# Rotating q and k with tokens on the partitions, in one transformer block with routed experts

**Profiler page.** One profiled execution on the slowest core, in us unless ns is written; L12 is line 12 of the kernel. 1 busy time (PEld: TensorE's weight loads), 2 busy tenths in 40 slices (PEclk: granted clock), 3 DMA queues, 4 the chain that ended last, 5 costly groups with the idle time before them and its releaser, 6 DMA issues.

```text
span 292.0 us, 8265 instructions
## 1 busy us (share of the span) xinstructions
PE 213.9 (73%) x2113; PEld 187.5 (64%) x2114; DVE 229.2 (78%) x983; ACT 165.7 (57%) x481; POOL 174.8 (60%) x169
## 2 busy tenths in 40 slices
PE   0778875888888888653028999999999999995000
PEld 0557764677777677542026989898998989994000
DVE  4338999999999999977936879788787878889052
ACT  3225764666666666655407777776777777863000
POOL 6001165776776677787500777777777778777500
PEclk9999999999999999955558999999999999999555
DMA  7999001111111111111723564444334343272199
GB/s 219 290 350 294 9 20 39 40 37 37 47 37 37 46 40 43 44 48 47 192 45 57 86 110 102 105 99 109 86 94 97 89 94 86 62 264 108 47 290 282
DMA packets 49829, 30.87 MB, mean 106 GB/s; under 512 B 35369, under 2 KB 42930, under 8 KB 49810
## 3 DMA queue, kind: packets, MB, share of 16 engines
q1 hardware_dynamic: 40608, 18.94, 25.9%
q0 software_dynamic: 4544, 9.48, 10.0%
q10 hardware_dynamic: 4658, 2.23, 2.6%
HBM read 11.90 MB, written 13.61 MB: 87 GB/s over the span
## 4 chain that ended last, share of the span: by engine, by line
issue 29%; DVE 28%; POOL 16%; PE 10%; DMA 10%; ACT 3%; POOLq 1%; SPq 1%; DVEq 1%; ACTq 0%
POOL ybuf L1292 13%; DVE st L650 4%; DVE rope_a L711 4%; DMA ybuf<-ys,dest 3%; DVE rope_b L711 3%; DMA slots<-rows,slot 2%; DVE nmax L726 2%; DMA wf<-ybuf 2%; POOL slots L1261 2%; DVE x_sb L741 2%; DVE rows L751 1%; DVE topi L782 1%; DVE qkT L720 1%; POOL rstd L1248 1%; PE bank L612 1%
## 5 line engine op out<-in xcount | busy, mean ns | idle before, releaser
L1292 POOL DMA_INDIRECT ybuf<-ys,dest x78 | 88.4, 1133 | 42.5 <-issue 23.9
L1204 ACT ACTIVATE hid<-bank,b1c 128x256 f32<-128x256 f32 x156 | 61.2, 475 | 39.9 <-PE bank L614 39.2
L1261 POOL DMA_INDIRECT slots<-rows,slot x64 | 64.3, 1005 | 25.1 <-issue 20.1
L632 PE MATMUL bank<-whl,hhl 128*128 x312 | 57.9, 220 | 0.0
L633 PE MATMUL bank<-whl,hhl 128*128 x312 | 57.6, 219 | 0.0
L631 PE MATMUL bank<-whl,hhl 128*128 x312 | 57.5, 220 | 0.0
L612 PE MATMUL bank<-xtT,whl 128*128 128x256 f16 x156 | 43.3, 278 | 14.5 <-DMA xtT<-slots 13.0
L1038 DVE SCALAR_TENSOR_TENSOR hhl<-hid,hhl 128x1024 f16<-128x1024 f32 x39 | 47.8, 1226 | 1.3
L613 PE MATMUL bank<-xtT,whl 128*128 128x256 f16 x156 | 43.3, 277 | 0.0
L614 PE MATMUL bank<-xtT,whl 128*128 128x256 f16 x156 | 43.3, 277 | 0.0
L1036 DVE TENSOR_SCALAR hhl<-hid 128x1024 f16<-128x1024 f32 x39 | 27.1, 696 | 19.8 <-ACT hid L1204 19.1
(11 more groups left out here) (139 smaller groups left out, 475.3 us busy)
## 6 DMA issues: line engine op xcount, KB each, us to landing
wf<-w SPq DMA_DIRECT2D x1, 2048.0 KB, 9.6
wf<-ybuf SPq DMA_DIRECT2D x4, 512.0 KB, 6.0
wf<-ybuf SPq DMA_DIRECT2D x8, 256.0 KB, 5.4
out<-x_sb ACTq DMA_DIRECT2D x8, 256.0 KB, 4.7
ybuf<-ys,dest POOLq DMA_INDIRECT x78
slots<-padt SPq DMA_DIRECT2D x8, 133.0 KB, 3.7
slots<-rows,slot POOLq DMA_INDIRECT x64
slots<-padt SPq DMA_DIRECT2D x1, 931.0 KB, 6.0
```

What stands on the lines that cost most here:

```text
L632: nc.tensor.matmul(ps, hh, lo, start=False, stop=False)
L1204: op = nc.scalar.activation(hid[:, c % 2, k, :], ps_h[c % 2][k], ACT.Gelu, bias=b1c[:, bass.ds(e, 1), k], scale=1.0 / (XS * WS))
L1261: nc.gpsimd.indirect_dma_start(slots, bass.IndirectOffsetOnAxis(slot[:, par, a, k:k + 1], 0), rows[:, par, a, :], None).then_inc(scat[par] ...
L1292: nc.gpsimd.indirect_dma_start(ybuf, bass.IndirectOffsetOnAxis(dest[:, c % EU, a:a + 1], 0), ys[:, c % 3, a, :], None).then_inc(st_y[c % E ...
```

**Old kernel.**

- time, median of 3 runs: 296.17 us (295.01 to 296.75)
- profiled execution: 293.97 us, its span 292.0 us
- busy share of the span: DVE 78%, PE 73%, POOL 60%, ACT 57%
- first projection, first scores: start at 9.36 us, 18.42 us
- one step in the middle (first exponential to first exponential): 98.51 to 105.14: 6.63 us
- rotation operations of one batch: start at 105.98, 106.38, 106.77 and 107.16 us
- attend of one batch on TensorE: 107.60 to 108.43 us

**Task.**

```python
def rope_rotate(x):
    ...
    xp = x.reshape(x.shape[:-1] + (C // 2, 2))
    x_rot = jnp.stack((-xp[..., 1], xp[..., 0]), axis=-1).reshape(x.shape)
    return x * cos + x_rot * sin
...
    Q = rope_rotate(x @ Wq + bq)
    K = rope_rotate(x @ Wk + bk)
    V = x @ Wv + bv
    A = jnp.einsum('btc,bsc->bts', Q, K) / jnp.sqrt(jnp.float32(C))
    A = jnp.where(causal, A, -jnp.inf)
    P = jax.nn.softmax(A, axis=-1)
    out = jnp.einsum('bts,bsc->btc', P, V)
    return out @ Wo + bo
...
    x = x + _L0_attn_ref(_layernorm(x, axis=-1), ...)
    x = x + _L0_ffn_ref(_layernorm(x, axis=-1), ...)
```

**Modification.** q and k are now projected together with tokens on the partitions, in 256 columns for each half of the batch, from unswapped weights; the bias comes as a matrix multiplication ahead, as it already did for the values. The rotation reads the pairs in reversed order from PSUM. The sum then has channels on the free axis, so four transposes on TensorE and one copy on ScalarE bring it back to the layout that the scores need. On TensorE the order is new: the transposes of q and k of c-1 come ahead of the transposes of c, the scores of c-1 stand in front of the projection of c as before, and the value projection of c follows the q/k projection in the same step (before it came one step later). On ScalarE the value copy is now the last work of step c. The bias rows are split into three parts before the first projection.

```diff
-        ps_q = bank[1][:, :]
-        ps_k = bank[2][:, :]
-        ps_v = bank[3][:, 0:SEQ].rearrange("p (a c) -> p a c", a=NT)
+        ps_qk = bank[1][:, :].rearrange("p (a c) -> p a c", a=NT)
+        ps_qk_swapped = ps_qk.rearrange("p a (c two) -> p a c two", two=2)[:, :, :, ::-1]
+        ps_v = bank[2][:, 0:SEQ].rearrange("p (a c) -> p a c", a=NT)
+        ps_qkT = bank[3][:, :]
...
-            def project(i, c, ps, first, done, read):
+            def project(i, c, ps, read, lo, hi, done):
 
                 q, par = AU * i + c, c % 2
                 if isinstance(i, int) and c == 0:
-                    pe.wait_ge(ld_wqk, 32)
+                    pe.wait_ge(ld_wqk, 16)
+                    pe.wait_ge(ld_cb, 16)
+                    pe.wait_ge(wvo_ok, 2)
+                    pe.wait_ge(brow_ok, 8)
                 pe.wait_ge(xnT_ok, q + 1)
                 if not isinstance(i, int) or c >= 1:
                     pe.wait_ge(read, q)
+                for a in range(NT):
+                    nc.tensor.matmul(ps[:, a, :], ones_b, brow_b[:, lo:hi], start=True, stop=False)
+                    mm = nc.tensor.matmul(ps[:, a, :], xnT[:, par, a * P:(a + 1) * P], wqkv_sb[:, lo:hi],
+                                          start=False, stop=True)
+                mm.then_inc(done, 1)
+
+            def transpose_qk(i, c):
+
+                q, par = AU * i + c, c % 2
+                pe.wait_ge(qk_ok, q + 1)
+                if not isinstance(i, int) or c >= 1:
+                    pe.wait_ge(qkT_ok, q)
                 for n in range(2):
-                    mm = nc.tensor.matmul(ps[:, n * SEQ:(n + 1) * SEQ], wqk_sb[:, (first + n) * C:(first + n + 1) * C],
-                                          xnT[:, par, :], start=True, stop=True)
-                mm.then_inc(done, 1)
-
-            def values(i, c):
-
-                q, par = AU * i + c, c % 2
-                pe.wait_ge(xnT_ok, q + 1)
-                if isinstance(i, int) and c == 0:
-                    pe.wait_ge(wvo_ok, 2)
-                    pe.wait_ge(ld_cb, 16)
-                    pe.wait_ge(crow_ok, 8)
-                if not isinstance(i, int) or c >= 1:
-                    pe.wait_ge(v_ok, q)
-                for a in range(NT):
-                    nc.tensor.matmul(ps_v[:, a, :], ones_b, crow_b[:], start=True, stop=False)
-                    mm = nc.tensor.matmul(ps_v[:, a, :], xnT[:, par, a * P:(a + 1) * P], wvo[:], start=False, stop=True)
-                mm.then_inc(v_mm, 1)
+                    for a in range(NT):
+                        at = (NT * n + a) * P
+                        mm = nc.tensor.transpose(ps_qkT[:, at:at + P], qk[:, par, a, n, :], ident)
+                mm.then_inc(qkT_mm, 1)
 
             def scores(i, c):
                 q, par = AU * i + c, c % 2
-                if isinstance(i, int) and c == 0:
-                    pe.wait_ge(ld_cb, 16)
-                pe.wait_ge(qk_ok, q + 1)
+                pe.wait_ge(qkT_ok, q + 1)
...
             def step(i, c):
                 if has(i, c - 2, B):
                     transpose_prob(i, c - 2)
-                if has(i, c - 1, B):
-                    values(i, c - 1)
 
                 last = isinstance(i, int) and c - 2 == B - 1
                 if last:
@@ -578,20 +575,22 @@
                     transpose_xn2(i, c - 3)
                 if has(i, c - 2, B) and not last:
                     attend(i, c - 2)
+                if has(i, c - 1, B):
+                    transpose_qk(i, c - 1)
+                if isinstance(i, int) and c == 0:
+                    fold_weights()
                 if has(i, c, B):
                     transpose_xn(i, c)
-                if isinstance(i, int) and c == 0:
-                    fold_weights()
                 if has(i, c - 3, B):
                     logits(i, c - 3)
                 if has(i, c - 1, B):
                     scores(i, c - 1)
                 if has(i, c, B):
-                    project(i, c, ps_k, 2, k_mm, rope_k_ok)
+                    project(i, c, ps_qk, rope_ok, 0, 2 * C, qk_mm)
                 if has(i, c - 3, B):
                     positions(i, c - 3)
                 if has(i, c, B):
-                    project(i, c, ps_q, 0, q_mm, rope_q_ok)
+                    project(i, c, ps_v, v_ok, 2 * C, 3 * C, v_mm)
...
-            def rope(i, c, n):
+            def rope(i, c):
 
                 q, par = AU * i + c, c % 2
                 if isinstance(i, int) and c == 0:
-                    dve.wait_ge(ld_wqk, 32)
                     dve.wait_ge(ld_rope, 16)
 
-                dve.wait_ge((q_mm, k_mm)[n], q + 1)
-                for m, dst in enumerate((rope_a, rope_b)):
-                    op = nc.vector.scalar_tensor_tensor(
-                        out=dst[:, par, n * SEQ:(n + 1) * SEQ], in0=(ps_q, ps_k)[n][:, m * SEQ:(m + 1) * SEQ],
-                        scalar=bcol_sb[:, 2 * n + m:2 * n + m + 1], in1=cos_sin[n][m],
-                        op0=ALU.add, op1=ALU.mult)
-                op.then_inc((rope_q_ok, rope_k_ok)[n], 1)
+                dve.wait_ge(qk_mm, q + 1)
+                nc.vector.tensor_tensor(rope_a[:, par, :].rearrange("p (a c) -> p a c", a=NT), ps_qk, cos_t, ALU.mult)
+                nc.vector.tensor_tensor(rope_b[:, par, :].rearrange("p (a c two) -> p a c two", a=NT, two=2),
+                                        ps_qk_swapped, sin_pairs, ALU.mult).then_inc(rope_ok, 1)
 
             def add_rope(i, c):
                 q, par = AU * i + c, c % 2
-                dve.wait_ge(rope_q_ok, q + 1)
-                nc.vector.tensor_tensor(qkT[:, par, :], rope_a[:, par, :], rope_b[:, par, :], ALU.add).then_inc(qk_ok, 1)
+                dve.wait_ge(rope_ok, q + 1)
+                if not isinstance(i, int) or c >= 2:
+                    dve.wait_ge(qkT_mm, q - 1)
+                nc.vector.tensor_tensor(qk[:, par].rearrange("p a n c -> p (a n c)"), rope_a[:, par, :], rope_b[:, par, :],
+                                        ALU.add).then_inc(qk_ok, 1)
...
-                     (shifts, -2), (slot_by_expert, -3), (lambda i, c: rope(i, c, 1), 0),
-                     (lambda i, c: rope(i, c, 0), 0), (rows_weight_second, -3), (slot_picked, -3),
+                     (shifts, -2), (slot_by_expert, -3), (rope, 0), (rows_weight_second, -3), (slot_picked, -3),
                      (ln1_mean_var, 2), (rows_weight_difference, -3), (slot_rows, -3), (add_rope, 0),
                      (ln1_stats, 3), (seen_before_next, -3)]
 
             def step(i, c):
+                if isinstance(i, int) and c == 0:
+                    split_brow()
...
+            def copy_qkT(i, c):
+                q, par = AU * i + c, c % 2
+                act.wait_ge(qkT_mm, q + 1)
+                if not isinstance(i, int) or c >= 2:
+                    act.wait_ge(s_mm, q - 1)
+                nc.scalar.copy(qkT[:, par, :], ps_qkT).then_inc(qkT_ok, 1)
...
+                if has(i, c - 1, B):
+                    copy_qkT(i, c - 1)
+                if isinstance(i, int) and c == 0:
+                    copy_folded()
                 if has(i, c, B):
                     copy_xnT(i, c)
-                if isinstance(i, int) and c == 0:
-                    copy_folded()
-                if has(i, c - 1, B):
-                    copy_v(i, c - 1)
                 if has(i, c - 3, B):
                     rows_high(i, c - 3)
                 if isinstance(i, int):
@@ -1187,6 +1192,8 @@
                         weights_high(n)
                 if has(i, c - 3, B):
                     gap_exp(i, c - 3)
+                if has(i, c, B):
+                    copy_v(i, c)
...
-    for at, t in ((CF_COS_Q, cos * scale), (CF_SIN_Q, sin * scale), (CF_COS_K, cos), (CF_SIN_K, sin)):
-        cf[:, at:at + SEQ] = t
+    for at, t in ((CF_COS, cos), (CF_SIN, sin)):
+        t = t.T.reshape(NT, P, 1, C).transpose(1, 0, 2, 3)
+        cf[:, at:at + 2 * SEQ] = np.concatenate([t * scale, t], axis=2).reshape(P, 2 * SEQ)
...
-        "wqk": np.concatenate([wq, swapped(wq), wk, swapped(wk)], axis=1),
+        "wqk": np.concatenate([wq, wk], axis=1),
         "wvT": np.ascontiguousarray(take("L0_attn_Wv").T),
         "wo": take("L0_attn_Wo"),
-        "bcol": np.stack([bq, swapped(bq), bk, swapped(bk)], axis=1),
+        "bqk": np.concatenate([bq, bk]).reshape(1, 2 * C),
```

More of the change, by code:

```diff
@@ L43 @@
 XS, WS, HS = 64.0, 64.0, 16.0
-CF_COS_Q, CF_SIN_Q, CF_COS_K, CF_SIN_K = 0, SEQ, 2 * SEQ, 3 * SEQ
+CF_COS, CF_SIN = 0, 2 * SEQ
 CF_ID = 4 * SEQ
@@ L61, with block_kernel @@
 EXPERT_TURNS = (TILES - 1 - EXPERT_HEAD) // EXPERT_UNROLL
-def block_kernel(nc, x, wqk, wvT, wo, bcol, bv, bo, wr, w1, b1, w2, b2, cf, cb, out):
+def block_kernel(nc, x, wqk, wvT, wo, bqk, bv, bo, wr, w1, b1, w2, b2, cf, cb, out):
     ctx = ExitStack()
@@ L85, in block_kernel @@
         cb_sb = sb("cb_sb", [P, CB_N], BF16)
-        wqk_sb = sb("wqk_sb", [P, 4 * C], F32)
+        wqkv_sb = sb("wqkv_sb", [P, 3 * C], F32)
         wvT_sb = sb("wvT_sb", [P, C], F32)
```

(57 more changed lines are left out.)

**Predicted.** The prediction took the pace to pass from the vector engine (6.6 to 6.7 us a batch) to the ring (7.2 to 7.4): 0.65 us more over some 15 batches, 10 us, giving 305.5 us, range 297.5 to 311.

**Effect.** The kernel now needs 10.8% more time.

The changed kernel took 327.27 us, the median of 4 runs (323.44 to 328.29), against 295.59 us for the kernel before in the same comparison: a ratio of 1.108, with a 95% interval of 1.102 to 1.114. It is 31.7 us slower.

A forecast was written before the change was run, and what follows sets the result against it.

The forecast's parts named there:

- The side: Whole kernel: slower by over 0.5%, chance 0.81; within 0.5% 0.07; faster by over 0.5% 0.12.
- The sum: Attention stage: the ring takes 0.65 us more a batch than before, over some 15 batches, 10 us.
- the ring: Attention stage: scores through attend to the next scores in one row, 7.5 us, less overlap 7.2 to 7.4 a batch.
- The start: Kernel start: about even, as the first projection waits for the folded bias, but its scores waited for that already.
- The gain on the vector engine: Attention-stage rotations: 1.57 us to an estimated 1.31, so 0.26 us a batch and 4 us over 16 batches.
- the step before: Attention stage of the kernel before: one batch takes 6.6 to 6.7 us, paced by the vector engine.

**Why the prediction missed the size.**

**The side and the mechanism held.** The forecast was that a copy of values, put last in ScalarE's step, would hold back the exponentials of the batch before it, and so chain scores, both projections, the copy, exponentials, attend, the transposes of q and k and the next scores into one ring, a chain whose last piece starts its first one again. This is the main cause of the measured outcome, 327.27 against 295.59 us: with ScalarE's value copy alone put back behind the copy of the transposed tokens, and everything else as changed, the kernel took 293.78 us; with only the value projection and its copy moved, in the old layout, it took 327.69 to 333.43 us.

**The sum failed by a term that it lacked, the clock.** The prediction took every TensorE row from the kernel before, where the loop ran at the full clock, and gave 10 us. In the changed kernel the ring leaves TensorE waiting for the exponentials in each step (20.3 us in 15 waits, the longest 1.6), and the granted clock went down to 0.5 and up again several times between 48 and 160 us. TensorE's work on the ring takes nearly twice as long then: scores took 1.74 us up to the next projection (132.85 to 134.59 us) instead of 0.93 at the full clock (97.58 to 98.51). Busy time of the stretch from 132 to 136 us, its granted clock 0.50, and the two lines of the timeline:

```profile
132.00:136.00 4.00, 4.00 (x17) 3.21 (x16) 2.62 (x21) 1.32 (x4) 1.31 (x3) 0.50 0.05 17
```
```profile
132.85 0.78 PE L501 MATMUL bank<-qkT 128*128 128x128 f32 x2
...
134.59 0.42 PE L478 MATMUL bank<-brow_b,cb_sb 128*128 128x256 bf16 x1
```

Steps in the middle at the full clock took 7.7 to 7.8 us, those with a stretch at half the clock 9.3 to 10.6, and these were 8 of 15. With TensorE's gap filled by eight matrix multiplications whose result is not used, the clock stayed at 1.00 and the kernel took 309.44 us instead of 327.27: about 18 us, over half of the loss. The Trainium skill, in "TensorE: Matmul & The Clock Gate", section "A second HAM failure mode: psum-queue depth-cycling", says that short idle times between groups of matrix multiplications can make the clock swing between its two levels. The trace agrees: the clock went between 0.50 and 1.00 with no wait of TensorE for the exponentials above 1.6 us.

**The ring was closed too short.** The prediction added the pieces of the ring up to 7.5 us, from rows of the kernel before, and took 0.1 to 0.3 off for overlapping latencies. In a step at the full clock the ring measured 7.8 us (exponentials at 93.44 and 101.26 us), and over all 15 steps with the gap filled 7.7. No overlap shortened the sum: the value projection took 0.87 us to its copy instead of 0.7, the copy of the transposed q and k 0.64 instead of 0.55, and the positions of an older batch (0.12 us), which stand between the two projections, were left out; only the way from the exponentials to the end of the probability copy was shorter, 2.04 us (93.44 to 95.48) instead of 2.25. At the full clock the ring cost 11.7 us against the predicted 10. That these lie so near is in part luck: the step before was put at 6.6 to 6.7 us, where the mean of its 15 steps was 6.88, and the two errors partly cancel.

**The start was not even.** The prediction let the later first projection be hidden, since its scores had waited for the bias rows already. First scores went from 18.42 to 20.07 us, the first exponentials from 20.92 to 23.22. The bias rows themselves were ready at 12.5 us; the projection waited for a DMA of constants (cb, 9.8 us from issue to landing), issued behind the loads of x:

```profile
14.26 0.37 PE L478 MATMUL bank<-brow_b,cb_sb 128*128 128x256 bf16 x1 [4.26 <-DMA cb_sb<-cb]
```

This is the first projection in the changed kernel's timeline; before, it started at 9.36 us.

**The gain on the vector engine was real and underrated.** The prediction estimated 1.31 us for both rotation operations; in the kernel with ScalarE's value copy put back the operation behind them starts 1.19 us after the first (99.09 to 100.28 us), against 1.57 before. That is 0.38 us a batch instead of 0.26, or 6 us over 16 batches. But the whole time shows little of it. With the value copy alone put back, where the vector engine sets the pace again, the kernel was level with the one before; with the value projection put back as well it was about 1 us faster. In these two 1.8 to 1.9 us go at the start, and some in new waits of the vector engine for the logits (2.9 us from 20 to 124 us with the copy alone back), which now come behind the transposes of q and k. The rest was not traced further.

**What to carry to other kernels.**

In a software pipeline the last work of one step on an engine stands in front of the next step's first; before moving a copy there, follow what it waits for, and ask whether the step's critical work queues behind it. A ring sets the step by the sum of its pieces, so every piece put into it counts; and if it leaves TensorE waiting in each step, price its rows at the lower clock as well (here 18.1 of the 29.8 us that the 15 steps lost). A layout change and a change of order in one edit should be timed apart: here the layout with the old order was good for about 1 us, and the order cost over 30.

**What the runs showed of the hardware that was not expected.**

Adding 1.04 us of matrix multiplications a step, in a gap where TensorE waited, made the changed kernel 18 us faster, with the clock at 1.00 from 20 to 140 us. The length of a single wait did not decide it here: in the kernel before, TensorE waited up to 2.9 us for the vector engine in a step (below: us in total, times, longest), at a clock of 1.00 throughout the loop. What the chip takes into account was not found out.

```profile
PE bank L555 <- DVE seen L814: 17.0, 13, 2.9
```

A rotation operation that reads each pair in reversed order from PSUM took 682 ns for 128x512 elements in float32, the same as the straight one (683 ns).
